# A recommender tower on one core: layer 1's bias moves into the contraction, and ScalarE's second write of layer 1's output goes

### What is the reference?

```python
e = stack([tbl_0[ids[:, 0]], ..., tbl_25[ids[:, 25]]], axis=1)       # 2048 x 26 x 128
sd = einsum('bfd,bd->bf', e, dense)
ss = einsum('bfd,bgd->bfg', e, e)
pairs = ss[:, iu, ju]                                                # upper triangle, 325
h = concatenate([dense, sd, pairs, dense], axis=1)                   # 2048 x 607
h = maximum(h @ W_top1 + b_top1, 0.0)                                # 607 x 512
h = maximum(h @ W_top2 + b_top2, 0.0)                                # 512 x 256
y = h @ W_top3                                                       # 256 x 1
```

### Which lines change?

The bias of layer 1 becomes row 117 of the second slice of w1 (the first slice of pairs), and the matching row of the input is set to 1.0 by a memset. The matmuls that read the input's high part in that slice have 118 rows. ScalarE writes h1_hi alone, and no longer the rectified sum back to PSUM. VectorE makes h1_lo from PSUM in one instruction, max(x, 0) - h1_hi, after one wait in place of two.

```diff
--- before.py
+++ after.py
@@ -194,7 +194,6 @@
         w2_hi = sb("w2_hi", [P, N1, H2], F32R)
         w2_lo = sb("w2_lo", [P, N1, H2], F32R)
         w3_sb = sb("w3_sb", [P, N2])
-        b1_sb = sb("b1_sb", [P, N1])
         b2_sb = sb("b2_sb", [P, N2])
         table_hi = sb("table_hi", [RK, LOOKUPS, K_ROWS, D], F32R)
         table_lo = sb("table_lo", [RK, LOOKUPS, K_ROWS, D], F32R)
@@ -247,6 +246,7 @@
         late_bank = [ctx.enter_context(nc.psum_tensor(f"late_bank{i}", [P, BANK], F32)) for i in range(2)]
 
         ident_made = sem("ident_made")
+        ones_made = sem("ones_made")
         numbers_made = sem("numbers_made")
         numbers_ready = sem("numbers_ready")
         weights_loaded = sem("weights_loaded")
@@ -287,7 +287,6 @@
         dense_hi_made = sem("dense_hi_made")
         dense_split = sem("dense_split")
         h1_summed = sem("h1_summed")
-        h1_made = sem("h1_made")
         h1_hi_made = sem("h1_hi_made")
         h1_split = sem("h1_split")
         h1_used = sem("h1_used")
@@ -306,7 +305,7 @@
             (w1_again, w1[dense_again:dense_again + D, :]),
             (w2_raw.rearrange("p (k n) -> p k n", k=N1), w2.rearrange("(k p) n -> p k n", p=P)),
             (w3_sb[:], w3),
-            (b1_sb[:], b1),
+            (w1_raw[PK:PK + 1, 1, :].rearrange("o (n p) -> o n p", n=N1), b1.rearrange("p n -> n p").unsqueeze(0)),
             (b2_sb[:], b2),
         ]
         index_tiles = ids.rearrange("(n p) f -> p n f", p=P)
@@ -466,9 +465,9 @@
                 return s - 2
             return s - (3 if s < LATE else 1)
 
-        def height(k):
-
-            return P if k == 0 else PK
+        def height(k, low=False):
+
+            return P if k == 0 else PK + int(k == 1 and not low)
 
         block = ctx.enter_context(nc.Block())
 
@@ -545,7 +544,7 @@
                 if s == 4:
                     load_dense(1)
             for to, of in weight_loads:
-                sp.dma_start(to, of).then_inc(weights_loaded, DMA)
+                sp.dma_start(to, of, allow_slow_non_contiguous=of.shape[0] == 1).then_inc(weights_loaded, DMA)
             load_index(2)
             load_dense(2)
             for chunk in CHUNKS[:-1]:
@@ -720,8 +719,9 @@
 
             def add_layer1(part, n, k):
 
-                p, cols = height(k), slice(n * P, (n + 1) * P)
+                cols = slice(n * P, (n + 1) * P)
                 for w, x in ((w1_hi, input_hi), (w1_hi, input_lo), (w1_lo, input_hi)):
+                    p = height(k, x is input_lo)
                     last = pe.matmul(h1_bank(part, n), w[0:p, k, cols], x[0:p, k, samples_of(part)],
                                      start=k == 0 and x is input_hi and w is w1_hi, stop=k == K1 - 1 and w is w1_lo)
                 return last
@@ -735,6 +735,7 @@
                         pe.wait_ge(weights_loaded, len(weight_loads) * DMA)
                         pe.wait_ge(w1_lo_made, K1)
                         pe.wait_ge(w2_lo_made, 1)
+                        pe.wait_ge(ones_made, 1)
 
                     pe.wait_ge(dense_split, TILES + part.first + part.tiles)
                     if part is not FINAL:
@@ -986,8 +987,7 @@
                     act.wait_ge(h1_used, part.n * (N1 - 1) + n - H1_SLOTS + 1)
 
                 act.wait_ge(h1_summed, part.n * N1 + n + 1)
-                for to, made in ((h1_slot(h1_hi, part, n), h1_hi_made), (h1_bank(part, n), h1_made)):
-                    nc.scalar.activation(to, h1_bank(part, n), ACT.Relu, bias=b1_sb[:, n:n + 1]).then_inc(made, 1)
+                nc.scalar.activation(h1_slot(h1_hi, part, n), h1_bank(part, n), ACT.Relu).then_inc(h1_hi_made, 1)
 
             def relu2(part, i):
 
@@ -1203,9 +1203,8 @@
 
 
                 dve.wait_ge(h1_hi_made, part.n * N1 + n + 1)
-                dve.wait_ge(h1_made, part.n * N1 + n + 1)
-                nc.vector.tensor_tensor(h1_slot(h1_lo, part, n), h1_bank(part, n),
-                                        h1_slot(h1_hi, part, n).bitcast(F32), ALU.subtract).then_inc(h1_split, 1)
+                nc.vector.scalar_tensor_tensor(h1_slot(h1_lo, part, n), h1_bank(part, n), 0.0,
+                                               h1_slot(h1_hi, part, n).bitcast(F32), ALU.max, ALU.subtract).then_inc(h1_split, 1)
 
             def work_off(chunk, following):
                 for t in range(TILES):
@@ -1291,6 +1290,7 @@
             dve.sem_inc(one_hot_used, HOTS)
             dve.sem_inc(dense_split, TILES)
 
+            nc.vector.memset(input_hi[96:P, 1, :].bitcast(F32), 1.0).then_inc(ones_made, 1)
             dve.wait_ge(id_rows_loaded, DMA)
             nc.vector.tensor_copy(id_values, id_rows).then_inc(id_values_made, 1)
             dve.wait_ge(numbers_made, 1)
```

### What did one profiled run look like?

One profiled execution on the slowest core, in us unless ns is written; L12 is line 12 of the kernel. 1 busy time (PEld: TensorE's weight loads), 2 busy tenths in 40 slices (PEclk: granted clock), 3 DMA queues, 4 the chain that ended last, 5 costly groups with the idle time before them and its releaser, 6 DMA issues.

```text
span 372.9 us, 13943 instructions
## 1 busy us (share of the span) xinstructions
PE 348.2 (93%) x5585; PEld 274.7 (74%) x5585; DVE 251.9 (68%) x501; ACT 187.4 (50%) x320; POOL 264.1 (71%) x276
## 2 busy tenths in 40 slices
PE   2899997969999999999999999999999999899987
PEld 0566675757778888887778887887778777779876
DVE  0689989938788773588798763878789672545241
ACT  3365578753713434757614435677313445534443
POOL 6777778777777777777777777777777777777200
PEclk9999999996999999899999999999999999989999
DMA  7999114234333323234333322243343222122000
GB/s 181 245 245 240 52 50 100 54 94 114 93 95 84 94 69 84 60 103 102 90 96 90 103 60 79 67 109 94 91 109 88 57 58 53 51 57 55 24 4 1
DMA packets 20799, 33.52 MB, mean 90 GB/s; under 512 B 8256, under 2 KB 11217, under 8 KB 20735
## 3 DMA queue, kind: packets, MB, share of 16 engines
q0 software_dynamic: 8608, 17.65, 19.0%
q1 hardware_dynamic: 12127, 14.98, 15.2%
HBM read 32.60 MB, written 0.01 MB: 87 GB/s over the span
## 4 chain that ended last, share of the span: by engine, by line
PE 24%; POOL 18%; issue 7%; DMA 1%; ACT 1%; POOLq 0%; DVE 0%; DVEq 0%; ACTq 0%
POOL rows L607 18%; PE gram_bank L677 4%; PE late_bank L725 3%; PE turn_bank L658 2%; PE late_bank L631 2%; PE late_bank L632 2%; PE spare_bank L771 1%; DMA rows<-in_tbl_dram,index 1%; PE spare_bank L631 1%; PE gram_bank L631 1%; PE gram_bank L632 1%; PE spare_bank L632 1%; PE gram_bank L771 1%; PE gram_bank L705 1%; PE turn_bank L795 1%
## 5 line engine op out<-in xcount | busy, mean ns | idle before, releaser
L607 POOL DMA_INDIRECT rows<-in_tbl_dram,index x269 | 263.3, 979 | 83.0 <-issue 79.8
L1176 DVE TENSOR_TENSOR one_hot<-table_ids,row_number 125x512 fp32r<-125x512 int32 x216 | 134.6, 682 | 33.3 <-PE gram_bank L632 13.1
L419 ACT COPY turned<-turn_bank 128x512 f32<-128x512 f32 (+1 forms) x69 | 68.2, 1032 | 44.9 <-PE turn_bank L658 40.9
L631 PE MATMUL late_bank<-one_hot,table_hi 125*128 125x512 f32 x168 | 73.4, 437 | 5.2 <-DVE one_hot L1176 3.4
L632 PE MATMUL late_bank<-one_hot,table_lo 125*128 125x512 f32 x168 | 68.8, 409 | 0.0
L677 PEld LDWEIGHTS gram_bank<-turned 128*27 128x27 f32 x4096 | 45.7, 106 | 20.0 <-issue 15.9
L677 PE MATMUL gram_bank<-turned 128*27 128x26 f32 x4096 | 55.8, 193 | 3.2 <-DVE turned L433 1.4
L631 PEld LDWEIGHTS late_bank<-one_hot,table_hi 125*128 125x128 f32 x168 | 33.2, 198 | 20.2 <-issue 5.5
L658 PE MATMUL turn_bank<-ident,rows 128*128 128x128 f32 x285 | 44.1, 279 | 3.0 <-DMA rows<-in_tbl_dram,index 1.5
L658 PEld LDWEIGHTS turn_bank<-ident,rows 128*128 128x128 f32 x285 | 35.4, 144 | 12.4 <-issue 3.2
L1174 DVE TENSOR_SCALAR one_hot<-looked_up,row_number_sb 125x512 fp32r<-125x512 f32 x72 | 32.7, 497 | 12.9 <-issue 6.4
(11 more groups left out here) (140 smaller groups left out, 458.6 us busy)
## 6 DMA issues: line engine op xcount, KB each, us to landing
table_ids<-in_ids_by_table_dram SPq DMA_DIRECT2D x27, 256.0 KB, 3.4
fetched<-in_tbl_dram SPq DMA_DIRECT2D x384, 0.5 KB
rows<-in_tbl_dram,index POOLq DMA_INDIRECT x269
turned<-in_tbl_dram SPq DMA_DIRECT2D x6, 448.0 KB, 13.1
looked_up<-in_tbl_dram SPq DMA_DIRECT2D x3, 448.0 KB, 5.8
rows<-in_r_dense_features_dram SPq DMA_DIRECT2D x16, 64.0 KB, 1.9
gram<-in_W_top_dram SPq DMA_DIRECT2D x1, 702.0 KB
gram<-in_W_top_dram SPq DMA_DIRECT2D x1, 512.0 KB
```

The costliest lines, as they stand in the source:

```text
L419: copy(to[:, f0:f1], of).then_inc(rows_copied[n % 2], 1)
L607: pool.indirect_dma_start(out=rows[:, row % RING_ROWS, :], out_offset=None, in_=tables[f], in_offset=bass.IndirectOffsetOnAxis(ap=index[:, ...
L631: pe.matmul(bank, table_hi[:, s, k, :], hot, start=k == 0, stop=False)
L1176: last = nc.vector.tensor_tensor(hot, table_ids[0:RK, (chunk.n * LOOKUPS + s) % ID_SLOTS, 0:wide], row_number[0:RK, k:k + 1].broadcast_to( ...
```

### What were the times without the change?

| what | before |
|---|---|
| median time, us | 375.72 |
| profiled execution, its own time / its span, us | 374.74 / 372.9 |
| TensorE matmuls busy | 348.2 us, 93% |
| GpSimd busy | 264.1 us, 71% |
| VectorE busy | 251.9 us, 68% |
| ScalarE busy | 187.4 us, 50% |
| gathers (L607) | x269, 263.3 us, mean 979 ns; idle before them 83.0 us, 79.8 us of it issue |
| mean granted TensorE clock | 0.982 |

### Faster or slower?

About level: a run takes 0.33% less time than it did.

The changed kernel takes 374.28 us (median of 22 runs, 373.50 to 376.15). The kernel before, run beside it, takes 375.43 us (22 runs, 374.11 to 376.73). The ratio is 0.9967, with a 95% interval of 0.9956 to 0.9979: faster by about 1.2 us. The interval reaches across the line of 0.3% that the prediction had drawn between faster and the same. The profiled execution after has a span of 371.8 us against 372.9 us.

What follows compares the result with a forecast made beforehand. GpSimd's gathers set the pace until the last rows arrive, then TensorE sets the end. Gains of 0.75, 0.20 and 0.15 us sum to 1.1 us, for a forecast of 374.6 us, range 373.2 to 376.3 us.

Steps and rivals of the forecast that it cites:

- Counting the rewrites before the last part as zero: Before the last gathers land, the 12 full-width PSUM rewrites that ScalarE loses only make slack, so they gain zero.
- The sum, by TensorE's idle times: After 348 us, TensorE's two idle times and slow first matmuls, 0.75, 0.20 and 0.15 us, give a gain of 1.1 us.
- The first pause: TensorE's idle time waiting for h_lo of the last part's first block; all 0.75 us was to go.
- The second: TensorE's idle time before the last block of layer 2, read from the weight load's row; all 0.20 us was to go.
- The 0.15 us for slow first matmuls after both pauses: TensorE's first matmuls after its two idle times in the last part run slow; 0.15 us was added to the gain.
- The step that failed: In the last part's first block, VectorE would start right after h_hi, at about 362.7 us, and end near 363.15 us.
- a separate wait: Between ScalarE's rewrite and VectorE's instruction in the last part's first block, a wait listed together with 0.41 us of issue.
- one semaphore less and no rewrite: What was to let VectorE start right after h_hi in the last part's first block, so TensorE's 0.75 us goes.
- The extra row costs nothing: The contraction's added bias row costs zero, as a matmul's time goes by its columns.
- The way to a slower kernel: Loading 512 single bias values slows eight gathers by 0.3 us each: 2.4 us, giving 377.0 us; slower had chance 0.13.

### Why was the prediction right?

The prediction was 374.6 us, a gain of 1.1 us, all of it after the last gathers; measured were 374.28 us and a gain of about 1.2 us (ratio 0.9967) over 375.43 us. The prediction counted from 375.72 us, so 0.3 us of its distance from 374.28 us comes from there.

**The main cause.** In the last part nothing but TensorE's next layer is left to do, so TensorE stood still until h_lo, the low part that VectorE makes of layer 1's output, was ready. The change shortens the way there: from the start of ScalarE's h_hi to the end of VectorE's h_lo the first block took 1.71 us and takes 0.84 us, and TensorE's two pauses of 0.75 and 0.20 us are gone. The stretch from that part's first layer-1 matmul to the end of the last copy went from 10.73 to 9.63 us, while the work ahead of it ended at 360.71 and 360.62 us. With ScalarE's rewrite (its second write of a block, the rectified sum back to PSUM) and VectorE's wait for it put back in that part alone, the stretch is 10.11 us. With both put back everywhere else, and not there, it is 9.57 us and the kernel took 373.79 us, a ratio of 0.9958 to the kernel before. That the gain lies in the last part is shown by this run: its interval (0.9938 to 0.9979) leaves no room for a loss of the gain. How much of it each piece there is worth rests on the traces, one for each kernel.

**Counting the rewrites before the last part as zero** was right by the same run: the stream of gathers runs there with hardly a loss. GpSimd's waits for TensorE were never longer than its normal 0.3 us gap, before and after.

**The sum, by TensorE's idle times**, was 0.75 + 0.20 + 0.15 = 1.1 us, and 1.10 us was measured. The total agrees better than its terms, which is partly luck. The first pause, put at 0.75 us, gave 0.87 us: matmuls in an unbroken stream start 0.12 us apart while each row lasts 0.28 us, so the idle time shown leaves out about 0.16 us that the pause costs (0.75 and 0.16 are 0.91 us, of which 0.04 us did not come back). The second, put at 0.20 us, gave 0.12 us: its 0.20 us was read from the weight load's row, while the matmuls' starts moved together by 0.16 us, of which slightly slower matmuls took back 0.04 us. The 0.15 us for slow first matmuls after both pauses was 0.11 us, all of it at the second pause (0.38 us before, 0.28 us after). At the first pause the matmul takes 0.39 us in both kernels.

**The step that failed is what the chain between h_hi and h_lo was made of.** The prediction put the 0.41 us of issue ahead of VectorE's instruction beside "a separate wait", and gave "one semaphore less and no rewrite" as what removes it. The 0.41 us did go, but for another reason, and that was luck. The runs show three parts in place of that:

- 0.48 us belong to the rewrite and the wait for it (10.11 us with them in the last part, 9.63 us without).
- 0.29 us belong to the bias operand of ScalarE's instructions, which the prediction had not counted. With a column of zeros as the operand the stretch was 10.39 us, without an operand 10.10 us; the instruction that makes h_hi takes 0.47 us with it and 0.39 us without. The Trainium skill ("ScalarE: Activation LUTs", section "What ACT_TABLE_LOAD costs") says that each per-partition pointer operand adds about 93 ns to an activation, and the trace agrees to 0.01 us.
- 0.39 us of the stretch (10.73 to 10.34 us) are the pause of 0.41 us, and it is neither a wait's nor the rewrite's. A second wait added to the changed kernel left VectorE starting 0.03 us after h_hi. One memset more at the start of VectorE's stream in the kernel before, with all else unchanged, made the pause 0.04 us and the stretch 10.34 us. So it hangs on the place in the instruction stream: it is in both traces of the kernel before and in none of the seven traces of kernels whose stream differs, of which this one, with the memset alone, was traced once. Why it is there stays open. In both traces of the kernel before, a transfer of an instruction queue begins at 364.1 us, and with the memset it lies before 360 us. But the pause ends at 363.47 us, so VectorE was not waiting for that transfer, and the profile doesn't say which engine the transfer serves. The Trainium skill ("Runtime: NRT & Kernel Launch", section "Instruction fetch mechanics") says that instructions arrive in blocks while the one before runs, and that crossing from one to the next is mostly hidden; whether the pause of 0.37 us is such a crossing, no run here shows.

With 0.05 us that the extra row takes back (below), the parts add up to the 1.1 us. So about a third of the gain came by accident of where the instructions lie, and another change to VectorE's stream might give it back.

**The extra row costs nothing** was nearly right. With bias row and an operand of zeros the stretch was 10.39 us, against 10.34 us for the kernel before with one memset. These 0.05 us are likely the row's: in the last part a run of nine layer-1 matmuls takes 1.07 to 1.08 us in the six traces with the row and 1.05 to 1.06 us in the three without, and the run of twelve behind it 1.43 to 1.45 us and 1.41 to 1.43 us.

**The way to a slower kernel**, the load of 512 single values slowing the gathers, did not come. Its queue was held 7.3 us longer, until 34.75 us, but the 39 gathers between 8 and 60 us kept GpSimd busy for 40.17 us in place of 40.42 us.

**What stays open.** Why the pause of 0.41 us hangs on the place in VectorE's stream is not known. With the bias row in place, but the rewrite, both waits and the plain subtraction kept and no bias operand, the stretch shrank by 0.63 us but the median was 375.70 us, equal to the kernel before, with an interval of 0.18% on either side. The times agree with the traces within their intervals, but can't confirm a part of the gain by itself. With the rewrite and its wait put back in the last part alone the kernel took 374.60 us, a ratio of 0.9975 with an interval of 0.9954 to 0.9995, which holds both the whole gain and half of it. The work ahead of the last part's layers ended anywhere from 360.6 to 363.1 us in the nine traces, with no order by kernel; the last gather began between 345.77 and 347.72 us. That spread is larger than any change of the last part, and it is likely what makes single executions differ.

### What carries over to other kernels?

Work taken off an engine counts only where another stands waiting for it: of 20 rewrites removed, only the four at the very end counted, with 0.48 of the 1.10 us. Size such a gain by what the waiting engine loses, from the start of its last instruction ahead of the pause to the start of the next, and leave a bias operand out of activations on a latency-bound chain where the sum can carry the bias. A pause of a few tenths ahead of one instruction, with nothing awaited and none ahead of its neighbours, should be tested with one dummy instruction ahead of it before it is put down to the code around it.

### What did the runs show of the hardware that was not expected?

- An activation of 128x256 from PSUM takes 0.47 us with a per-partition bias and 0.39 us without, when it writes the rounded high part. Writing back to PSUM it takes 0.44 and 0.38 us. Two in a row follow each other after 0.37 and 0.28 us.
- VectorE's instruction with three inputs, max and subtract, takes as long as the plain subtraction: 0.42 us for 128x256 and 0.69 us for 128x512.
- A wait that is already met, ahead of a VectorE instruction, adds nothing that the trace shows: 0.03 us from h_hi's end to the start with two waits, as with one.
- The same VectorE instruction started 0.37 us later in both traces of one kernel than in the one trace of the same kernel with a memset more far ahead of it (0.41 us of issue against 0.04 us). The reason is not known.
- Matmuls of 128x256 in an unbroken stream start about 0.12 us apart, while the trace shows 0.28 us for each. Idle time shown ahead of a matmul is then about 0.16 us less than what the pause costs.
- Loading 512 floats one by one into one partition held SyncE's queue for 8.72 us (7.95 to 9.08 us in the five other traces with this load), about as long as the 128 pairs of values of the other bias beside it (9.13 us).
